# First FFN of a two-layer gated block: outputs and queries reordered, rounding in halves, statistics moved into the drain

**Profile.** How to read it: one execution, slowest core, us unless ns; L and a number is a source line. 1 busy time by engine, 2 the same in 40 slices (tenths; PEclk the granted TensorE clock), 3 DMA queues, 4 the chain that set the end, 5 groups by cost and what they waited for, 6 DMA issues and landing times.

```text
span 595.1 us, 10736 instructions
## 1 busy us (share of the span) xinstructions
PE 484.1 (81%) x4003; PEld 326.0 (55%) x4003; DVE 385.5 (65%) x1196; ACT 251.2 (42%) x552; POOL 133.7 (22%) x147
## 2 busy tenths in 40 slices
PE   6557459999999978858637999999999985698984
PEld 3334236766666645633525666766666662465663
DVE  4357538888787754588976555555555546788972
ACT  3322217656756632616621535535535442222220
POOL 2212011354565443202020211211202000112120
PEclk9887659999999977968987999999999997999997
DMA  4877846556536550221034456466255000000000
GB/s 111 183 146 275 246 100 133 133 112 148 125 73 134 115 136 8 66 52 40 1 80 108 124 120 134 108 124 140 66 100 137 7 2 0 1 8 17 9 16 16
DMA packets 42343, 54.37 MB, mean 91 GB/s; under 512 B 19068, under 2 KB 35260, under 8 KB 40718
## 3 DMA queue, kind: packets, MB, share of 16 engines
q1 hardware_dynamic: 42018, 53.15, 38.3%
q10 hardware_dynamic: 272, 0.52, 0.3%
HBM read 40.53 MB, written 12.95 MB: 90 GB/s over the span
## 4 chain that ended last, share of the span: by engine, by line
PE 33%; issue 19%; DVE 17%; ACT 3%; DMA 1%; POOL 1%; SPq 0%; POOLq 0%; ACTq 0%; DVEq 0%
PE psum L1658 4%; PE psum L1404 4%; PE psum L1473 3%; PE psum L1460 3%; PE psum L1675 3%; PE psum L1442 3%; DVE arena L1025 2%; PE psum L1506 2%; PE psum L1421 2%; PE psum L1382 2%; PE psum L1332 1%; DVE arena L1021 1%; PE psum L1666 1%; DVE arena L999 1%; PE psum L1456 1%
## 5 line engine op out<-in xcount | busy, mean ns | idle before, releaser
L1442 PE MATMUL psum<-arena 99*112 99x375 bf16 (+1 forms) x256 | 87.9, 361 | 36.7 <-issue 18.5
L747 ACT ACTIVATE arena<-psum 125x448 f32<-125x448 f32 x192 | 94.0, 543 | 51.3 <-PE psum L1460 50.3
L1025 DVE CUSTOM_DVE_ANT_0 arena<-psum,maskqk 112x375 bf16<-112x375 f32 x128 | 68.4, 546 | 40.7 <-issue 39.1
L1021 DVE TENSOR_REDUCE arena<-psum 112x1 f32<-112x375 f32 x128 | 66.1, 543 | 36.6 <-PE psum L1442 34.0
L530 POOL TENSOR_TENSOR arena<-arena 128x750 f32<-128x750 f32 (+1 forms) x32 | 34.1, 1065 | 228.6 <-ACT arena L715 228.6
L1460 PEld LDWEIGHTS psum<-arena 102*125 102x125 bf16 x768 | 67.9, 142 | 14.1 <-ACT arena L747 3.8
L1460 PE MATMUL psum<-arena 102*125 102x112 bf16 x768 | 72.0, 226 | 2.0 <-ACT arena L747 2.0
L1442 PEld LDWEIGHTS psum<-arena 99*112 99x112 bf16 (+1 forms) x256 | 34.0, 136 | 65.0 <-issue 48.0
L1473 PE MATMUL psum<-arena 125*32 125x112 f32 x1536 | 58.9, 273 | 0.0
L1404 PE MATMUL psum<-arena,w_k 128*128 128x375 f32 x128 | 52.6, 539 | 1.0 <-DVE arena L988 1.0
L1421 PE MATMUL psum<-w_v,arena 128*125 128x256 f32 x192 | 52.3, 398 | 1.1 <-ACT arena L706 1.1
(11 more groups left out here) (193 smaller groups left out, 739.1 us busy)
## 6 DMA issues: line engine op xcount, KB each, us to landing
k_scr<-arena SPq DMA_DIRECT2D x48, 187.5 KB, 2.7
arena<-k_scr SPq DMA_DIRECT2D x16, 562.5 KB, 6.5
arena<-k_scr SPq DMA_DIRECT2D x16, 375.0 KB, 7.6
arena<-in_ctx_n SPq DMA_DIRECT2D x8, 375.0 KB
arena<-k_scr SPq DMA_DIRECT2D x16, 187.5 KB, 8.6
arena<-in_ctx_T SPq DMA_DIRECT2D x8, 375.0 KB, 3.4
q_scr<-arena SPq DMA_DIRECT2D x48, 56.0 KB, 2.7
arena<-q_scr SPq DMA_DIRECT2D x16, 168.0 KB, 3.0
```

What stands on the lines that cost most here:

```text
L747: act.activation(pr[k % NP], t_bank[k % 2][0:KP, 0:GROUP * SQ], ACT.Exp).then_inc(s["p_ready"], 1)
L1021: dve.tensor_reduce(nmax[:, k:k + 1], s_bank[at_bank][0:SQ, 0:SK], AX.X, ALU.max, negate=True).then_inc(s["nmax_ready"], 1)
L1025: dve.tensor_tensor_reduce(masked[at_bank], s_bank[at_bank][0:SQ, 0:SK], maskqk[:, :], 1.0, -2 * INF, ALU.add, ALU.max, accum_out=nmax[:, ...
L1442: pe.matmul(s_bank[at % NS][0:SQ, 0:SK], qx[i][0:rows, k, :], kx[i][0:rows, k, :], start=True, stop=True).then_inc(s["s_mm"], 1)
```

**Old kernel.**

| what | value |
| --- | --- |
| median of three runs (594.35 to 598.79) | 597.68 us |
| profiled execution, and its span | 596.91 us, 595.1 us |
| busy share of the span: PE, DVE, ACT, POOL | 81%, 65%, 42%, 22% |
| drain of the first attention: first exponentials | 238.90 us |
| last residual add of the first attention starts | 257.07 us |
| first gate matmul of the first FFN | 268.59 us |
| first output product of the first FFN | 290.34 us |
| first scores of layer 1 | 312.02 us |
| last residual add of the second attention starts | 498.51 us |
| first gate matmul of the second FFN | 501.96 us |

**Reference program.**

```python
def _act_fake_quant(x, clip_factor):
    scale = jax.nn.sigmoid(clip_factor) * jnp.max(jnp.abs(x)) / QMAX
    return jnp.clip(_ste_round(x / scale), -QMAX - 1.0, QMAX) * scale
...
xq = _act_fake_quant(x, clip_x[0])          # x is layer-normed
gate = jnp.einsum('bsh,ih->bsi', xq, _weight_fake_quant(w_gate))
up = jnp.einsum('bsh,ih->bsi', xq, _weight_fake_quant(w_up))
h = _act_fake_quant(jax.nn.silu(gate) * up, clip_down[0])
return jnp.einsum('bsi,hi->bsh', h, _weight_fake_quant(w_down))
```

**Modification.** In the drain the token moments (`TV`) and deviations (`TS`) come at the front, and the norms, normalised tokens (`ZN`) and their maximum (`ZM`) of seven batches get places of their own ahead of the last normalisation (`D`); in the second attention `ZN` also holds the first quantisation of the second FFN. The first rounding is done in two halves, ACT rounding the first. In the output stage DVE clips two quarters, adds outputs 0 and 1, takes their statistics, and clips the other quarters between the steps of the first two queries; GpSimd adds outputs 2 to 7, which DVE only scales. ACT and PE take the queries earlier in their order, PE uses three PSUM banks instead of four for the outputs, and the vectors scaled by DVE rotate over four buffers. Some semaphores of the prologue are merged.

```diff
 DRAIN = (
-    "T0 T1 NV0 T2 T3 PV0 PV1 nkh NV1 T4 T5 PV2 PV3 NV2 WT0 T6 T7 PV4 PV5 nkm WT1 T8 T9 WT2 PV6 PV7 TV WT3 T10 T11 PV8 PV9 "
-    "WT4 PV10 PV11 E WT5 TS D G OUT",
-    "T0 T1 T2 T3 PV0 PV1 T4 T5 PV2 PV3 T6 T7 PV4 PV5 T8 T9 PV6 PV7 TV T10 T11 PV8 PV9 PV10 PV11 E TS D G OUT",
+    "T0 TV T1 NV0 T2 TS T3 PV0 PV1 nkh NV1 T4 T5 PV2 PV3 NV2 ZN WT0 T6 T7 PV4 PV5 nkm WT1 T8 T9 WT2 PV6 PV7 ZM WT3 T10 T11 PV8 PV9 "
+    "WT4 PV10 PV11 E WT5 D G OUT",
+    "T0 TV T1 T2 TS T3 PV0 PV1 T4 T5 PV2 PV3 T6 T7 ZN PV4 PV5 T8 T9 PV6 PV7 T10 T11 PV8 PV9 PV10 PV11 E D G OUT",
...
+            def token_outputs():
+
+                for b in range(2, NB):
+                    pool.wait_ge(g0["y_scaled"], b + 1)
+                    pool.tensor_tensor(x[:, b, :], x[:, b, :], yts[b % len(yts)], ALU.add).then_inc(g0["y_done"], 1)
...
+                    token_outputs()
...
+            act.wait_ge(g0["zclip_ready"], 1)
+            act.activation(zq[:, 0:NB // 2], z[:, 0:NB // 2], ACT.Copy, bias=-ROUND_INT).then_inc(g0["zqa_ready"], 1)
             act.wait_ge(g0["zT_mm"], 1)
-            act.activation(zT[:, 0, :], banks[0].bitcast(BF16)[:, 0:NB * SQ], ACT.Copy).then_inc(g0["zT0_ready"], 1)
+            for kk in range(HALF):
+                act.activation(zT[:, kk, 0:NB * SQ // 2], banks[kk].bitcast(BF16)[:, 0:NB * SQ // 2], ACT.Copy
+                               ).then_inc(g0["zT0_ready"], 1)
...
-            for q in range(1, 4):
+
+            def round_hidden(q):
+
                 cols = slice(q * 2 * SQ, (q + 1) * 2 * SQ)
                 act.wait_ge(g0["hclip_ready"], q)
                 act.activation(hq[:, :, cols], hT[:, :, cols], ACT.Copy, bias=-ROUND_INT).then_inc(g0["hq_rest_ready"], 1)
-
+            round_hidden(1)
             token_deviations(NORM["first_1"], 0, 2)
             act.wait_ge(attn[0]["q_stored"], NB * 48)
-            for name, n in (("QX", 0), ("Q", 0), ("qh", 0), ("QX", 1), ("qm", 0), ("Q", 1)):
+            round_hidden(2)
+            prep_step(1, "QX", 0, 0)
+            prep_step(1, "Q", 0, 0)
+            prep_step(1, "qh", 0, 0)
+            round_hidden(3)
+            for name, n in (("qm", 0), ("QX", 1), ("Q", 1)):
...
-                            if turn == NB:
-                                token_norms(TAIL_NORM[l], 0, NB - 1)
-                            if turn == NB and l == 0:
+                        elif kind == "ZM":
+                            normalised_maximum(0, NB - 1)
+                        elif kind == "ZN":
+                            token_norms(TAIL_NORM[l], 0, NB - 1)
+                            if l == 0:
                                 normalised_tokens(0, NB - 1)
-                                normalised_maximum(0, NB - 1)
-                            elif turn == NB:
+                            else:
...
-            chain(dve.tensor_scalar(zr, z, gm[0:SQ, 3:4], QMAX, ALU.mult, ALU.min))
-            chain(dve.tensor_scalar(z, zr, -QMAX - 1.0, ROUND_INT, ALU.max, ALU.add))
-            dve.tensor_scalar(zq, z, ROUND_INT, None, ALU.subtract).then_inc(g0["zq_ready"], 1)
+            for h in range(2):
+                part = slice(h * NB // 2, (h + 1) * NB // 2)
+                chain(dve.tensor_scalar(zr[:, part], z[:, part], gm[0:SQ, 3:4], QMAX, ALU.mult, ALU.min))
+                last = dve.tensor_scalar(z[:, part], zr[:, part], -QMAX - 1.0, ROUND_INT, ALU.max, ALU.add)
+                if h == 0:
+                    last.then_inc(g0["zclip_ready"], 1)
+                else:
+                    chain(last)
+                    dve.tensor_scalar(zq[:, part], z[:, part], ROUND_INT, None, ALU.subtract).then_inc(g0["zq_ready"], 1)
...
-            dve.tensor_copy(zT[:, 1, :], banks[1].bitcast(BF16)[:, 0:NB * SQ]).then_inc(g0["zT1_ready"], 1)
             NH = NB * SQ // 2
+            for kk in range(HALF):
+                dve.tensor_copy(zT[:, kk, NH:], banks[2 + kk].bitcast(BF16)[:, 0:NH]).then_inc(g0["zT1_ready"], 1)
...
-            for q in range(4):
+
+            def clip_hidden(q):
+
                 cols = slice(q * 2 * SQ, (q + 1) * 2 * SQ)
                 chain(dve.tensor_scalar(hT[:, :, cols], hT[:, :, cols], gm[:, 11:12], QMAX, ALU.mult, ALU.min))
-                last = dve.tensor_scalar(hT[:, :, cols], hT[:, :, cols], -QMAX - 1.0, ROUND_INT, ALU.max, ALU.add)
-                if q:
-                    last.then_inc(g0["hclip_ready"], 1)
-                else:
-                    chain(last)
-                    dve.tensor_scalar(hq[:, :, cols], hT[:, :, cols], ROUND_INT, None, ALU.subtract).then_inc(g0["hq_ready"], 1)
-            for b in range(NB):
+                return dve.tensor_scalar(hT[:, :, cols], hT[:, :, cols], -QMAX - 1.0, ROUND_INT, ALU.max, ALU.add)
+
+            def scale_output(b):
+
                 dve.wait_ge(g0["down_mm"], b + 1)
-                chain(dve.tensor_tensor(yt[b % 2], banks[b % 4][0:SQ, 0:D], sd_bc, ALU.mult))
-                dve.tensor_tensor(x[:, b, :], x[:, b, :], yt[b % 2], ALU.add).then_inc(g0["y_done"], 1)
-                dve.wait_ge(g0["y_done"], b + 1)
-                if b == 1:
-                    token_moments(0, 2)
-                elif b == 2:
-                    token_norms(NORM["first_1"], 0, 2)
-                if b in (2, 5):
-                    n = int(b == 5)
-                    if n:
-                        dve.wait_ge(attn[1]["xT_mm"], 1)
-                    dve.tensor_scalar(xn, x[:, n, :], x_mv[:, n, 0:1], ln_r[:, n:n + 1], ALU.subtract, ALU.mult
-                                      ).then_inc(attn[1]["xn_ready"], 1)
+                if b >= len(yts):
+                    dve.wait_ge(g0["y_done"], b + 1 - len(yts))
+                return dve.tensor_tensor(yts[b % len(yts)], banks[DOWN_BANKS[b % 3]][0:SQ, 0:D], sd_bc, ALU.mult)
+
+            def normalise_first(n):
+
+                if n:
+                    dve.wait_ge(attn[1]["xT_mm"], n)
+                dve.tensor_scalar(xn, x[:, n, :], x_mv[:, n, 0:1], ln_r[:, n:n + 1], ALU.subtract, ALU.mult
+                                  ).then_inc(attn[1]["xn_ready"], 1)
+
+            chain(clip_hidden(0))
+            dve.tensor_scalar(hq[:, :, 0:2 * SQ], hT[:, :, 0:2 * SQ], ROUND_INT, None, ALU.subtract).then_inc(g0["hq_ready"], 1)
+            clip_hidden(1).then_inc(g0["hclip_ready"], 1)
+            for b in range(2):
+                scale_output(b).then_inc(g0["y_scaled"], 1)
+                dve.wait_ge(g0["y_scaled"], b + 1)
+                dve.tensor_tensor(x[:, b, :], x[:, b, :], yts[b], ALU.add).then_inc(g0["y_done"], 1)
+            dve.wait_ge(g0["y_done"], 2)
+            token_moments(0, 2)
+            clip_hidden(2).then_inc(g0["hclip_ready"], 1)
+            token_norms(NORM["first_1"], 0, 2)
+            normalise_first(0)
+            clip_hidden(3).then_inc(g0["hclip_ready"], 1)
+            normalise_first(1)
+            for b in range(2, NB):
+                scale_output(b).then_inc(g0["y_scaled"], 1)
+            dve.wait_ge(g0["y_done"], NB)
...
-            pe.wait_ge(g0["zq_ready"], 1)
-            for kk in range(HALF):
-                for b in range(NB):
-                    last = pe.transpose(banks[kk].bitcast(BF16)[:, b * SQ:(b + 1) * SQ], zq[:, b, kk * 128:kk * 128 + 128],
-                                        identb[0:SQ, 0, 0:SQ])
+            for h, ready in ((0, "zqa_ready"), (1, "zq_ready")):
+                pe.wait_ge(g0[ready], 1)
+                for kk in range(HALF):
+                    for b in range(NB // 2):
+                        last = pe.transpose(banks[2 * h + kk].bitcast(BF16)[:, b * SQ:(b + 1) * SQ],
+                                            zq[:, h * NB // 2 + b, kk * 128:kk * 128 + 128], identb[0:SQ, 0, 0:SQ])
                 last.then_inc(g0["zT_mm"], 1)
-            pe.wait_ge(g0["diag_ready"], 1)
+            pe.wait_ge(g0["zq_ready"], 2)
             for f in range(HALF):
                 last = pe.matmul(banks[6][0:SQ, f * 128:f * 128 + 128], ones[:, 0:SQ], diag[:, f, :], start=True, stop=True)
             last.then_inc(g0["sd_mm"], 1)
-            pe.wait_ge(g0["zT0_ready"], 1)
-            pe.wait_ge(g0["zT1_ready"], 1)
+            pe.wait_ge(g0["zT0_ready"], HALF)
...
-                if b >= 4:
-                    pe.wait_ge(g0["y_done"], b - 3)
+                if b >= 3:
+                    pe.wait_ge(g0["y_scaled"], b - 2)
                 for f in range(FC):
-                    last = pe.matmul(banks[b % 4][0:SQ, 0:D], hq[:, f, b * SQ:(b + 1) * SQ], wT0[2][:, f * D:(f + 1) * D],
+                    last = pe.matmul(banks[DOWN_BANKS[b % 3]][0:SQ, 0:D], hq[:, f, b * SQ:(b + 1) * SQ], wT0[2][:, f * D:(f + 1) * D],
                                      start=f == 0, stop=f == FC - 1)
                 last.then_inc(g0["down_mm"], 1)
-                if b == 5:
+                if b == 2:
                     prep_step(1, "QX", 0, 0)
+                elif b == 3:
+                    prep_step(1, "Q", 0, 0)
+                elif b == 5:
```

(62 more changed lines are left out.)

**Predicted.** The prediction took a chain across engines, not any engine's throughput, as the bound where the change acts. Terms of -1.3, -0.9, -1.5 and -1.5 us gave -5.2, from 597.68 to about 592.3 us, range 588.5 to 596.5.

**Outcome.** New time over old: 0.9892, so faster.

The changed kernel takes 590.05 us (median of 20 runs, 584.68 to 596.24), the kernel before 596.69 us in 20 runs beside them: a ratio of 0.9892, 95% interval 0.9869 to 0.9915, or 6.4 us of 596.7. The ratio is of fast runs and leaves out the changed kernel's one slow run, 596.24 us. The profiled execution took 587.75 us with a span of 585.9 us.

What follows compares the result with a forecast made beforehand.

Steps and rivals of the forecast that it cites:

- main claim: Where the change acts, a chain across engines bounds the time, so every microsecond taken off it comes off the end.
- First drain: End of the first attention: 2.2 us off the residual's wait, 0.5 off copies, 1.4 back for ACT's wait; net -1.3 us.
- Second drain: End of the second attention: residual add no longer behind a quantisation, 2.6 us gained, ACT's wait takes 1.0 back; net -1.5.
- Rounding in halves: Three DVE passes before the transposes: in halves, ACT taking one pass, the gate matmuls start about 0.9 us sooner.
- First query: First FFN's output stage: normalised tokens earlier, ACT's rounding returns 0.5 us; layer 1's first scores about 1.5 us sooner.
- a risk: GpSimd's adds hold statistics 2 us past the first scores; with 3 us stalls in both drains, about 600 us.
- the four places: Both attentions' ends, the rounding before the gate matmuls and layer 1's first scores: together -5.2 us.

**Why the prediction was right or wrong.**

The forecast was 592.3 us and a drop of 5.2 us; the kernel takes 590.05 us, a ratio of 0.9892 (0.9869 to 0.9915), 6.4 us less. By the forecast's own terms the gain at the end of the second attention is 2.6 less 1.0, so 1.6 and not 1.5, and the sum 592.4. It also started from 597.68 us, the median of three runs, where twenty gave 596.69. Its main claim was that a chain across engines bounds these stages, so that time taken from it comes off the end. In the traces that held for the two drains and the rounding, and failed for the first query.

**The main cause is the work that left the end of the two drains.** In the old order DVE (VectorE) still had norms, tokens and a maximum to do when the last output product was ready, and the residual add stood behind them. Four kernels that all had the rounding in halves, with and without each of the two other parts, gave these ratios to the kernel before:

| | old output stage | new output stage |
| --- | --- | --- |
| old drains | 0.9996 (0.9964 to 1.0027) | 0.9967 (0.9934 to 0.9999) |
| new drains | 0.9922 (0.9889 to 0.9955) | 0.9892 (0.9869 to 0.9915) |

The drains' order is worth 0.0074 in one column and 0.0075 in the other, 4.5 us of the 6.4; with the two intervals of a column combined as root of squares the uncertainty is some 2.5 us each. In the traces they are worth 3.7 us. From the first exponential to the last residual add the first drain took 18.17 or 18.18 us in all four executions with the old order, and 16.25 or 16.26 in all three with the new one. From the end of the last full turn to the add the second took 21.80 to 21.82 us in the four, and 20.06, 20.07 and, in the changed kernel's own profile, 20.92 in the three. No run changed one drain alone.

**First drain, forecast 1.3 us gained, measured 1.9.** The forecast took off 2.2 us of the add's wait for DVE and 0.5 us of copies held up by the moments, and charged 1.4 us for ACT (ScalarE) waiting on the early statistics. In the profile before, the add came 2.28 us behind its product; after, 0.04. From the copy of the last sums to the product are 3.22 us instead of 3.74, the 0.5. ACT waited, and that copy came 1.2 us later (11.88 instead of 10.70 us behind the first exponential), a little less than charged. The remaining 0.33 us no term had: the product itself took 1.12 us at a granted clock of 1.00 instead of 1.45 at 0.73. The other three executions with the old order show the mechanism again: their product took 1.71 to 2.02 us at 0.52 to 0.61, the add's wait behind it shrank to 1.2 to 2.0 us, and the drain's length stayed 18.2, because DVE's queue and not the product set the time of the add. The step was right and its net a little too small.

**Second drain, forecast 1.5 us, measured 1.75.** The forecast moved the quantisation from in front of the residual add to an idle stretch of DVE, for 2.6 us, and charged 1.0 for ACT's wait. With the old output stage and the new drains the add came 0.03 us behind its product instead of 2.62, and ACT's wait cost 0.84. In the changed kernel's own profile only 0.9 us of it shows, because the last output product ran at the low clock there (1.98 us at 0.53, against 1.12).

**Rounding in halves, forecast 0.9 us, measured 0.9.** From the first rounding pass to the first gate matmul are 6.38 us in both executions with the old rounding, 5.47 or 5.48 in all five with the new one. The 1.11 us between the two profiles hold another 0.2 from ahead of the rounding: there two small matmuls took 0.58 us in the profile before and 0.38 in the other six. The kernel with the halves alone has a ratio too near 1 (0.9964 to 1.0027) to show a gain of that size in its time.

**First query, forecast 1.5 us at the first scores with the remaining statistics barely in time. That step failed.** The scores came 2.8 us sooner (18.84 instead of 21.68 us behind the first output product). But GpSimd's adds ended at 300.11 and the statistics, starting only then, kept DVE until 304.3, so the first score maximum came 3.2 us behind the scores: 22.05 us behind the first output product instead of 22.40, a gain of 0.35. Counted from that product on the time line of the kernel before, the forecast had the scores at 310.5 and the statistics done near 311; it came to 309.2 and 312.3. The forecast had this as a risk, adds that hold the statistics 2 us past the first scores; it was 3.2 us.

The adds were late by their place: GpSimd takes them behind the split of the first query, which ended at 296.02, though outputs 2 and 3 had been scaled by 291.85. No run put them ahead of the split. What the forecast also left out is that the load of the next keys waits for the same adds. In the two executions with these adds on GpSimd it was issued 2.4 us behind the query's load, and from that load's issue to the scores were 3.4 and 3.6 us; in the other five it was issued 1.4 us behind and these were 5.3 to 5.7 us. The query's splits were only 0.9 us sooner; the rest of the 2.8 us lies in this load. That the keys' load slows the query's is read from these seven; no run moved it alone. With the adds of outputs 2 to 7 on DVE instead, the statistics started 1.4 us sooner, the scores came 2.0 us later, the turn ended the same 55 us behind the first output product, and the kernel had a ratio of 0.9915 (0.9886 to 0.9943), not better.

**The sum came near in part by luck.** The traces give 1.9, 1.75, 0.9 and 0.35 us for the four places, and 0.2 from the clock ahead of the rounding, 5.1 in all: the first query fell 1.15 us short, and the drains and the clock made up for it. The measured 6.4 us (5.1 to 7.8 by the interval) cover that sum; what lies between is not assigned.

**What the output stage is worth stays open in size.** Its two contrasts in the table are 0.0029 and 0.0030, 1.8 us, each with an uncertainty larger than itself. The traces scatter too. From the first output product to the end of layer 1's first turn are 54.4, 54.6, 56.75 and 57.0 us with the old stage, 54.3 and 55.0 with the new one. The two levels of the old stage part in two places. In the long two the first scores came 1.0 us later (22.7 and 22.8 us behind the first output product instead of 21.7 and 21.8), and then TensorE's granted clock stayed at 0.50, the 1.2 GHz level, until 5 to 6 us behind the scores instead of about 3.5. Why these executions differ was not found; the two short ones had lost 3 to 4 us to the low clock in a turn upstream.

**4.8 of the 9.2 us between the two profiles have nothing to do with the change.** The turn ahead of the first drain took 23.9 us in the profile before and 20.1 after; in the profiles of five further kernels, with the same code there, 19.9 to 24.5. The only edit upstream, merged semaphores in the prologue, gave a ratio of 1.0015 (0.9987 to 1.0043) alone.

**What to carry to other kernels.**

At the end of a pipelined stage, look at what the engine that takes the last result has in its queue ahead of it: here 5 us of work on seven finished batches stood in DVE's queue ahead of an add, which so came 2.3 us behind its product. Putting that work into idle time earlier in both drains gave 4.5 us, the only part whose gain the times show clear of their noise, even though another engine's wait took 0.8 to 1.2 us back in each. When a first result is brought forward, follow every consumer of it: scores that came 2.8 us sooner met a DVE that was not free, and the first maximum over them came only 0.35 us sooner. Two profiles can differ by more than the change makes; compare them stretch by stretch between events of the same kind, and put down to the change only stretches whose code it touched.

**What the runs showed of the hardware.**

DVE stood still beside GpSimd. The seven token normalisations took 3.63 us in the changed kernel's first drain, where a GpSimd subtraction runs (columns: start us, us, engine, line, operation, tiles, count):

```profile
238.59 3.63 DVE L982 TENSOR_SCALAR arena<-x,x_mv,ln_r 112x256 f32<-112x256 f32 x7
...
239.27 1.51 POOL L531 TENSOR_TENSOR arena<-arena 128x750 f32<-128x750 f32 x1 [5.06 <-ACT arena L722]
```

In the changed kernel with both drains put back in the old order the same seven, with no GpSimd work beside them, took 2.35 us:

```profile
248.20 2.35 DVE L982 TENSOR_SCALAR arena<-x,x_mv,ln_r 112x256 f32<-112x256 f32 x7
```

The 1.28 us more are close to GpSimd's 1.51; the subtraction took 1.51 us without the normalisations too. All three executions with the new order show 3.63 or 3.64 us, all four with the old one 2.35. The Trainium skill ("SBUF — State Buffer", section "SBUF: two separate sides") says that DVE, in its two-port modes or with two SBUF inputs against a GpSimd instruction that reads SBUF, and GpSimd share a port pair as an exclusive lock, so that one stands still for the other's whole instruction. The rows agree with such a standstill; in which mode these normalisations run no row shows.

TensorE's clock stayed at its low level longer after the change. Windows of the changed kernel, the first beginning with the first scores of layer 1 (columns: stretch, its length, busy us and instructions of PE, PE's weight loads, DVE, ACT, POOL, then the granted clock, the DMA share and GB/s):

```profile
301.00:304.00 3.00, 2.85 (x7) 1.78 (x7) 2.29 (x13) 0.79 (x3) 0.32 (x1) 0.50 1.08 204
304.00:307.00 3.00, 2.06 (x6) 1.57 (x6) 2.28 (x13) 0.47 (x2) 2.39 (x5) 0.50 0.91 168
307.00:310.00 3.00, 3.00 (x9) 1.79 (x7) 1.09 (x6) 1.02 (x3) 0.00 (x0) 0.50 0.55 68
```

and before the change:

```profile
312.00:315.00 3.00, 2.98 (x9) 2.32 (x10) 1.57 (x9) 0.02 (x1) 0.06 (x1) 0.50 0.87 172
315.00:318.00 3.00, 2.75 (x13) 1.96 (x12) 1.95 (x12) 1.14 (x3) 0.00 (x0) 0.93 0.48 70
```

Both come out of an idle stretch at half the clock (0.50, the 1.2 GHz level). Before, it rose within the second window. After the change TensorE waited 0.94 us for DVE's first score maximum, and 9 us passed at 0.50. From the first maximum to the end of the turn are 33.0 us, against 32.0 before; how much of that the clock took no run separates. The Trainium skill ("TensorE: Matmul & The Clock Gate", "Part 1: The HAM clock gate") describes the low clock as the default that activity lifts; these rows agree with it.
